# A later place for the turn, the output projection and the residual in a pipelined cross-attention step

**Profiler page.** The page is one execution under the profiler, slowest core; times in us unless marked ns, Lnnn a source line. Parts: engine busy times, 40 slices in busy tenths (PEclk is TensorE's granted clock), DMA queues, the critical chain, the costliest instruction groups (busy, mean ns, idle before and its releaser), DMA issues.

```text
span 766.5 us, 20605 instructions; the slowest of 8 cores (724.8 to 766.5 us)
## 1 busy us (share of the span) xinstructions
PE 640.9 (84%) x6344; PEld 556.3 (73%) x6344; DVE 560.0 (73%) x2056; ACT 440.2 (57%) x1131; POOL 412.4 (54%) x666
## 2 busy tenths in 40 slices
PE   4999999999985069999995788999899999945757
PEld 3888887877774069999995677777777777623747
DVE  3789788888874456666664678888788888469993
ACT  2888877777762024444442577777777777212343
POOL 5344766676665555555552656677777653400603
PEclk9999999999995579999999799999999999956575
DMA  3222232310000012222242111222110100000000
GB/s 86 54 60 65 58 81 56 67 46 16 21 16 8 17 46 70 71 71 72 68 71 45 48 55 58 70 69 56 29 30 27 31 23 6 1 0 1 0 1 15
DMA packets 38397, 32.31 MB, mean 42 GB/s; under 512 B 8992, under 2 KB 32291, under 8 KB 38291
## 3 DMA queue, kind: packets, MB, share of 16 engines
q1 hardware_dynamic: 30928, 21.33, 10.7%
q0 software_dynamic: 6368, 8.89, 5.0%
q10 hardware_dynamic: 995, 0.77, 0.4%
HBM read 23.79 MB, written 7.18 MB: 40 GB/s over the span
## 4 chain that ended last, share of the span: by engine, by line
PE 55%; DVE 25%; issue 9%; another core or an unknown queue 4%; ACT 3%; POOL 1%; DVEq 1%; DMA 1%; SPq 0%; ACTq 0%; POOLq 0%
PE S L1149 9%; PE B L1160 8%; PE S L962 8%; DVE E L1396 5%; PE B L1017 4%; PE PT L979 4%; PE B L1001 4%; PE B L942 2%; PE B L1009 2%; DVE mx L1385 2%; DVE xn L1327 2%; PE B L943 2%; DVE On L1420 2%; PE B L933 2%
## 5 line engine op out<-in xcount | busy, mean ns | idle before, releaser
L962 PE MATMUL S<-Kbd,G 128*128 128x308 f32 x512 | 163.8, 444 | 2.2 <-ACT G L742 1.0
L742 ACT ACTIVATE G<-B,bq 32x128 f32<-32x128 f32 x256 | 91.9, 359 | 54.0 <-PE B L952 47.5
L617 POOL DMA_INDIRECT Xg<-x_rows,order x71 | 72.6, 1022 | 67.1 <-PE PT L1138 56.3
L1396 DVE TENSOR_TENSOR E<-S,mx 128x512 f32<-128x512 f32 (+1 forms) x256 | 108.4, 465 | 0.2
L1385 DVE TENSOR_REDUCE mx<-S 128x8 f32<-128x616 f32 x128 | 100.1, 782 | 9.7 <-PE S L962 7.4
L962 PEld LDWEIGHTS S<-Kbd,G 128*128 128x128 f32 x512 | 89.5, 194 | 23.7 <-issue 4.8
L772 ACT ACTIVATE PTs<-PT 128x512 f32<-128x512 f32 (+1 forms) x192 | 95.2, 522 | 18.2 <-PE PT L979 10.2
L750 ACT ACTIVATE E<-E 128x616 f32<-128x616 f32 x128 | 91.8, 717 | 6.8 <-DVE E L1396 2.6
L1001 PE MATMUL B<-Vbd,PTs 128*64 128x18 f32 x2048 | 81.7, 211 | 4.8 <-issue 3.0
L576 POOL TENSOR_TENSOR Kbd<-XK,hmask 128x308 f32<-128x308 f32 x64 | 45.1, 704 | 75.0 <-ACT XK L723 74.6
L1001 PEld LDWEIGHTS B<-Vbd,PTs 128*64 128x64 f32 x2048 | 72.9, 139 | 13.9 <-issue 7.8
(11 more groups left out here) (231 smaller groups left out, 1297.1 us busy)
## 6 DMA issues: line engine op xcount, KB each, us to landing
y_rows<-ysb SPq DMA_DIRECT2D x71, 64.0 KB
w<-in_w SPq DMA_DIRECT2D x16, 256.0 KB
ctxT<-in_ctxT SPq DMA_DIRECT2D x64, 58.0 KB
X<-in_x SPq DMA_DIRECT2D x8, 256.0 KB, 3.5
x_rows<-shared SPq DMA_DIRECT2D x32, 64.0 KB
Xg<-x_rows,order POOLq DMA_INDIRECT x71
id_rows<-ids,row_u POOLq DMA_INDIRECT x64
YG<-y_rows,slot_i POOLq DMA_INDIRECT x64
```

Of the source, the lines that this page charges most:

```text
L617: nc.gpsimd.indirect_dma_start(out=Xg[b % NX][:], out_offset=None, in_=x_rows, in_offset=bass.IndirectOffsetOnAxis(ap=order[:, b:b + 1], a ...
L742: cp = nc.scalar.activation(QZ[tile.par][rows, q, :], B6[rows, 0:P], ACT.Identity, bias=bq[l][rows, 0:1])
L962: mm = nc.tensor.matmul(SB[b][:, q % 2, 0:QH * LK], QZ[tile.par][:, q, :], Kbd[tile.par][:].rearrange("p h k -> p (h k)"), start=True, sto ...
L1396: sub = nc.vector.tensor_tensor(e, sc[:, :, :, k0:k1], mq[:, :, :, None].to_broadcast([P, 2, QH, k1 - k0]), ALU.subtract)
```

**Starting point.**

| | before |
|---|---|
| time, median of 3 runs | 766.38 us (764.83 to 768.62) |
| span of the profiled execution, slowest core | 766.5 us |
| TensorE busy | 640.9 us (84%) |
| VectorE busy | 560.0 us (73%) |
| ScalarE busy | 440.2 us (57%) |
| GpSimd busy | 412.4 us (54%) |
| TensorE's share of the chain that ended last | 55% |
| VectorE's share of that chain | 25% |

**Computes.**

```
x = x + tanh(g_xattn[0]) * xattn0(layernorm(x), ctx)      # x: 32 x 128 tokens x 128, ctx: 32 x 77 x 64
x = x + tanh(g_ffn[0])   * experts(layernorm(x))          # 8 experts, top 2
x = x + tanh(g_xattn[1]) * xattn1(layernorm(x), ctx)
x = x + tanh(g_ffn[1])   * product_keys(layernorm(x))

def xattn(x, z):                                          # 16 heads of 8
    Q, K, V = x @ Wq, z @ Wk, z @ Wv
    return (softmax(Q @ K.T / sqrt(8)) @ V) @ Wo
```

**Change tried.** The order of instructions on three engines changes; no instruction is added, dropped or resized, and no wait is changed. On TensorE the turn of tile t-1's output moves behind the second group of probability transposes, and its projection moves between the third and the fourth score product. On ScalarE the copy of the turned output moves behind the second copy of the transposed probabilities. On VectorE the reciprocal and the normalisation move behind other work at the start of the step, and the residual moves behind the first subtraction and the second maximum.

```diff
 # ScalarE
                     pt_evac(tile, 0)
-                    if not first(tile):
-                        ot_evac(tile + -1)
                     if has(tile + 2):
                         xk_evac(tile + 2)
                     if has(tile + 1):
                         v_evac(tile + 1)
                     pt_evac(tile, 1)
+                    if not first(tile):
+                        ot_evac(tile + -1)
                     pt_evac(tile, 2)
 # TensorE
                     probsT(tile, 0)
-                    if not first(tile):
-                        turn_o(tile + -1)
                     if l == 0:
                         routing(tile.t)
...
                     probsT(tile, 1)
+                    if not first(tile):
+                        turn_o(tile + -1)
                     probsT(tile, 2)
-                    if not first(tile):
-                        output(tile + -1)
...
                     if has(tile + 1):
                         scores(tile + 1, 2)
+                    if not first(tile):
+                        output(tile + -1)
+                    if has(tile + 1):
                         scores(tile + 1, 3)
 # VectorE
-                    if not first(tile):
-                        norm_sums(tile + -1)
                     for c in chosen_last:
                         choice_sums(c)
                     if l == 1 and has(tile + 3):
                         combine(at + 3, 0)
-                    if not first(tile):
-                        norm_outputs(tile + -1)
                     for c in ranked_last:
                         slot_weigh(c)
                     if l == 0 and at >= 2:
                         route_apply(at - 2)
+                    if l == 1 and at >= 2:
+                        normalise(at - 2)
+                    if not first(tile):
+                        norm_sums(tile + -1)
                     for c in ranked_last:
                         slot_sum(c)
-                    if l == 1 and at >= 2:
-                        normalise(at - 2)
                     if l == 1 and has(tile + 3):
                         combine(at + 3, 1)
+                    if not first(tile):
+                        norm_outputs(tile + -1)
...
+                    if has(tile + 1):
+                        shift(tile + 1, 0)
+                    if l == 0 and at >= 3:
+                        largest(at - 3)
+                    if has(tile + 1):
+                        maximum(tile + 1, 1)
                     if not first(tile):
                         if l == 0 and at == 1:
                             dve.wait_ge(s["tanh_set"], 1)
                         residual(tile + -1)
-                    if l == 0 and at >= 3:
-                        largest(at - 3)
-                    if has(tile + 1):
-                        shift(tile + 1, 0)
-                        maximum(tile + 1, 1)
```

**Effect.** New time over old: 1.0546, so slower.

The changed kernel takes 809.85 us (807.9 to 812.12, 4 runs) against 766.52 us before: ratio 1.0546, 95% interval 1.05 to 1.0592. It is slower by 43.3 us. Some executions of a kernel fall in a slower state; medians here are over all runs of a kernel, and ratios over the fast runs alone.

What follows compares the result with a forecast made beforehand. The prediction took a TensorE-VectorE ring to set each attention step: 9 to 10 us lost in layer 0, about 2 us regained in layer 1, +7 us in sum, giving 773.5 us, range 757 to 786.

Steps and rivals of the forecast that it cites:

- a ring of TensorE and VectorE: Attention layers: value products to end of fourth score product, then second maximum, then residual, then next value products; 7.0 us in layer 0.
- the wait before the turn would vanish: TensorE's wait before turning the normalised outputs, 0.77 us in layer 1, should vanish behind about 1.4 us of other work.
- a new wait for the residual would come: First value product waits for the residual, now behind the second maximum; TensorE has only 0.3 us to hide behind.
- the new step in layer 0: Layer 0 attention: TensorE's 5.90 us plus about 1.1 us for maximum, residual and hand-overs makes 7.0 us a step.
- The hand-over: From fourth score product to value products: maximum 0.79 and residual 0.29 us, partly overlapping, with two hand-overs, about 1.1 us together.
- TensorE's own stretch: Layer 0, value products to end of fourth score product: from 137.06 to 142.96 us without a stop, 5.90 us.
- the mean of layer 0: Layer 0 attention after the change: mean step of 7.05 us, allowing for routing work in later steps.
- the old step of layer 0: Layer 0 attention before the change: steps of 6.84 and about 6.2 us read, mean taken as 6.7 us.
- The loss per step: Layer 0 attention: 0.33 us lost in each of about 29 steps, 9 to 10 us in all.
- the step of layer 1: Layer 1 attention: 6.93 us before, 6.95 or a little less after; 0 to 0.1 us a step back, about 2 us.
- The parts outside attention: The MoE stage and the last stage: claimed untouched by the change.
- The stage bounds given ahead: Stage limits assumed for the kernel, with the attention of layer 1 ending at 620 us.

**Why the prediction was wrong.**

The direction and the main mechanism, a ring of TensorE and VectorE through the late residual, were right; the size was not, and in layer 1 not the direction either. Forecast was 773.5 us (757 to 786), measured 809.85: 43 us lost where 7 were forecast.

**The main cause.** The residual now stands on VectorE behind the second maximum. The value products of TensorE must wait for it, and the maximum must wait for TensorE's fourth score product. With the residual moved ahead of that maximum and all else as changed, the kernel took 763.06 us instead of 809.85, 0.9928 of the kernel before. With only the residual moved late in the kernel before, it took 801.35 instead of 768.4. So the residual's place makes about 33 us alone and, on top of the other moves, 42 to 47 us (809.85 against 767.68 and 763.06, the residual in its old place and just ahead of the maximum). The other moves alone make none in the kernel's time: 1.0006, interval 0.9978 to 1.0033.

**What the time hides.** The time is set by the slowest core, and in the kernel before the cores of one die took 756.6 to 766.5 us and those of the other 724.8 to 729.3. Medians of the cores' spans tell the two apart. On the slower die the change costs 44 us (759.9 to 803.9), and with the residual ahead of the maximum it is gone (758.6). On the quicker die it costs 67 us (726.7 to 793.3), and with the residual ahead of the maximum 23 are left (749.4); with the residual in its old place and all else changed it is 28 (754.3). So there the other moves cost something too, and the time does not show it.

**That the wait before the turn would vanish: right, but it was a wait of one die.** On the slowest core TensorE idled 26.4 us there ahead of matmuls before the change, in 40 waits, and 4.3 us in 4 waits after it. On the other die it had idled only 3.1 to 3.2 us in 5 waits, so there was almost nothing to win there. The difference begins at the reciprocal that the turn's input needs: on the four cores of the slower die it waited 16.5 to 22.8 us for what the profile calls another core or an unknown queue, on the others never. The 0.77 us read in layer 1 follow such a wait, of 0.88 us, ahead of the reciprocal at 525.29 us. What it waited for is open.

**That a new wait for the residual would come: right.** TensorE idles 55.3 us for it. The value products share a PSUM bank with the projected output that the residual reads. The Trainium skill, "PSUM — Partial Sum Buffer", section "PSUM bank collisions raise a hardware error", says to guard PSUM with semaphores by bank and quadrant rather than by address; no run here shows what a missing guard does, but the guard that this kernel has is what carries the late residual to TensorE.

**The first step that failed: the new step in layer 0, put at 5.90 + 1.1 = 7.0 us.** A quiet step measures 7.54. The hand-over, from the first instruction behind the fourth score product to the value products, is 1.35 us (163.08 to 164.43), not 1.1: the two durations alone were put at 0.79 + 0.29 = 1.08, so next to nothing was left for the hand-overs. Maximum and residual take 0.80 + 0.21, but the score product still runs for about 0.2 us when the next instruction's record begins, and another 0.14 us passes before TensorE starts. TensorE's own stretch is 6.19 us (156.89 to 163.08), not 5.90: the projection, now inside the ring, waits for ScalarE's copy. With only the residual late it was 5.86 (52.68 to 58.54), so the other moves added it. Putting that copy one place earlier alone took 11.9 us off. The forecast left ScalarE out of the ring.

**The second: the mean of layer 0, put at 7.05 us, 0.05 above the quiet step.** It is 7.90 on the slowest core. In 11 of the 28 steps looked at, the projection's matmuls waited between 0.30 and 0.93 us for the copy; in one step the clock granted to TensorE fell (below). On the other die the mean is 7.39 to 7.40 with the same routing work, and there is hardly such a wait (0.4 us, once). So what makes these steps long is not the routing work as such but something that delays the copy on one die; it stays open (below).

**The third: the old step of layer 0, put at 6.7.** It was 6.97 on the slowest core and 6.30 to 6.38 on the other die. The forecast read the step behind the value products at 137.06 us as about 6.2 us; the next ones start at 143.62, so it was 6.56. The loss per step was then put at 0.33 us, where 7.05 - 6.7 is 0.35; it measured 0.93 on the slowest core and 1.0 to 1.1 on the other die.

**The fourth: the step of layer 1, put at 6.93 before and 6.95 after, with 0 to 0.1 us a step expected back.** These two numbers give nothing back. The means are 6.84 and 7.28: the forecast promised 2 us, and 13.7 us were lost. A quiet step was 7.03 us and is 7.31 (5.96 + 1.35), for the two reasons above; that is 8.7 us over 31 steps. The rest has two parts, an estimate from the starts of the turns. About 3 us come from heavier steps that are no longer absorbed. The value products (L1001) of the kernel before, around a step with covariance work:

```profile
536.15 0.65 PE L1001 MATMUL B<-Vbd,PTs 128*64 128x18 f32 x16
...
544.07 0.65 PE L1001 MATMUL B<-Vbd,PTs 128*64 128x18 f32 x16
...
550.21 0.65 PE L1001 MATMUL B<-Vbd,PTs 128*64 128x18 f32 x16
```

The step with the covariance takes 7.92 us and the next one 6.14, together as long as two of 7.03. In the second one the turn, at 547.08, has no wait ahead of it: the idle time of a usual step pays for the extra work. The same pair after the change:

```profile
571.21 0.65 PE L1001 MATMUL B<-Vbd,PTs 128*64 128x18 f32 x16 [0.96 <-DVE X L1430]
...
579.08 0.65 PE L1001 MATMUL B<-Vbd,PTs 128*64 128x18 f32 x16 [0.96 <-DVE X L1430]
...
586.39 0.65 PE L1001 MATMUL B<-Vbd,PTs 128*64 128x18 f32 x16 [0.96 <-DVE X L1430]
```

7.87 and 7.31 us: the extra work is paid and nothing comes back, since the ring's two hand-overs lie one behind the other inside each step. About 2 us more come from the last steps, in which the next tiles' work is missing. They are why both means lie below the quiet step: from turn to turn the last four took 6.31, 6.01, 5.21 and 4.43 us before, and the last three 7.02, 6.27 and 4.40 after.

**The parts outside attention: right.** The experts and the product-key part took the same time. The stage bounds given ahead were rough for the slowest core: there the attention of layer 1 ended at about 654 us, not 620.

**Left open.** In some steps of layer 0 ScalarE starts a copy 0.3 to 1.4 us after the recorded end of the matmul it waits for; at 97.63 us in the changed kernel, after 0.88 us of idle time, it starts a copy of probabilities 1.39 us after the end of the matmul that filled them. It is neither new nor ScalarE's alone. In the kernel before, on core 3, the projection's record ends at 93.44 us and VectorE's residual, which waits for it, starts at 94.60, with the engine idle for the last 0.51 us. From 81 us on that core's steps, up to the last three, take 6.5 to 7.5 us, where those of the other die keep to 6.3 to 6.6. In each kernel of this document the steps of layer 0 are longer on the cores of one die. No run isolated it. It adds to the loss in layer 0 on the slowest core (with only the residual late, steps there take 8.4 to 8.9 us), but its cause is not known.

**What to carry to other kernels.**

When a wait is moved out of a software-pipelined step, follow every engine that now stands between two instructions of the same engine: "A's product, B's reduction, B's update, A's next product" costs both hand-overs in full in each step, with nothing for A to do meanwhile. An update that frees a bank for the next tile belongs ahead of a reduction that needs the newest product, even if it was ready long before and looks unurgent. Take the old step from the first and the last of its instructions in the stage, divided by the count, not from one quiet step, and look at a core of each die: the idle time of a pipeline with slack can absorb a heavy step, a closed ring can't, and a time set by the slowest core can hide what a change costs the others. The Trainium skill, "Perfetto Trace Analysis", section "Optimization Strategy", reads a gap that repeats in every step as a possible sign of too few buffers; here the gap of 0.85 to 0.96 us repeats in every step and the runs show that order alone made it and removed it, with the buffers unchanged. The tie itself is that two results share a bank; whether a bank of its own for the projected output would also remove the gap, no run tried.

**What the runs showed of the hardware.**

A hand-over from TensorE to VectorE and back cost more than the instructions on it: 1.35 us for 0.80 + 0.21 us of VectorE work, the rest being the tail of the product, 0.02 us before the maximum and 0.14 us between the end of the residual and TensorE's start.

The same program had mean steps in layer 0 of 6.30 to 6.38 us on the cores of one die and 6.84 to 6.97 on those of the other in the kernel before, with both dies at a mean granted clock of 0.913 over the whole execution.

TensorE's granted clock was 1.00 from 138.5 to 140.5 us in the kernel after, fell to 0.57 on average from 140.5 to 144.5 us, with products at up to twice their usual length (a group of score products took 2.27 us instead of 1.30), and was 1.00 again from 144.5 us:

```profile
138.50:140.50 2.00, 1.15 (x16) 0.80 (x15) 1.68 (x9) 1.04 (x3) 0.56 (x2) 1.00 1.01 313
140.50:144.50 4.00, 4.00 (x44) 3.24 (x42) 2.65 (x14) 2.11 (x5) 2.49 (x4) 0.57 0.11 33
144.50:146.00 1.50, 1.50 (x17) 1.50 (x16) 0.92 (x3) 0.73 (x2) 0.41 (x1) 1.00 0.02 0
```

The columns are the stretch and its length in us, busy us and instructions of TensorE, its weight loads, VectorE, ScalarE and GpSimd, the granted clock, the DMA share and GB/s. The mean of 0.57 lies near the lower of the clock's two levels, 1.2 of 2.4 GHz, so most of the stretch ran there. Just before it fell TensorE had waited 0.62 us ahead of a projection and 0.85 us ahead of the value products. The step with the fall took 9.12 us where a quiet one takes 7.5, so this cost about 1.6 us of the 43; it is one event in the traced layer 0 and not the cause of the loss.
